# Moving the one-hot marks, a group of table loads and the first candidate products ahead of other start-up work in a DLRM tower

## The edit

On the DMA queue, the two halves of w2 move behind the first ids row and the five tables. On TensorE, the candidates of quarter 0 move from between the 19th and the 20th V matmul to ahead of the first. On DVE, the marks of quarter 0 move ahead of the clearing of `diag` and ahead of the small steps that make the mask; the clearing moves behind these steps, and the fetch of quarter 0 moves ahead of the first group of products. The marks of quarter 1 move behind that group.

```diff
--- before.py
+++ after.py
@@ -22,7 +22,6 @@
 OF, NF, RP = 13, 5, 10
 ROWS = {13: 1250, 14: 1000, 15: 1000, 16: 1250, 17: 1000}
 NA = 125
-FETCH_AHEAD = 7
 assert all(n % RP == 0 and n // RP <= NA for n in ROWS.values())
 
 
@@ -227,9 +226,6 @@
             sp.dma_start(w1_sb[:], w1).then_inc(w1_in, 16)
             sp.dma_start(cols_sb[:], columns).then_inc(cols_in, 16)
             sp.dma_start(marks_sb[:], marks).then_inc(marks_in, 16)
-            for i in range(2):
-                ls = slice(i * F // 2, (i + 1) * F // 2)
-                sp.dma_start(w2_sb[:, ls], w2_t[:, ls]).then_inc(w2_in[i], 16)
             for q in range(NQ):
                 sp.dma_start(ids_row[:, q].rearrange("a (f s) -> a f s", f=NF),
                              bass.AP(ids_of.tensor, ids_of.offset + q * P, [[0, NA], [B, NF], [1, P]])).then_inc(row_in[q], 16)
@@ -237,6 +233,9 @@
                     for f in range(NF):
                         n = ROWS[OF + f] // RP
                         sp.dma_start(table_sb[0:n, f], tables[OF + f].rearrange("(a b) k -> a (b k)", b=RP)).then_inc(tables_in, 16)
+                    for i in range(2):
+                        ls = slice(i * F // 2, (i + 1) * F // 2)
+                        sp.dma_start(w2_sb[:, ls], w2_t[:, ls]).then_inc(w2_in[i], 16)
             sp.dma_start(wt1[:], w_top1[0:2 * P].rearrange("(c p) n -> p c n", p=P)).then_inc(mlp_in, 16)
             sp.dma_start(wt2[:], w_top2.rearrange("(c p) n -> p c n", p=P)).then_inc(mlp_in, 16)
             sp.wait_ge(padded, 2)
@@ -296,14 +295,13 @@
                     nc.tensor.matmul(candidates(q, f), hot[0:n, q, f * P:(f + 1) * P], table_sb[0:n, f],
                                      start=True, stop=True).then_inc(candidates_filled, 1)
 
+            candidates_of(0)
             pe.wait_ge(pairs_built, 1)
             pe.wait_ge(squares_laid, 1)
             pe.wait_ge(w2_in[0], 16)
             for l in range(F):
                 if ORDER[l] >= F // 2:
                     pe.wait_ge(w2_in[1], 16)
-                if l == F - FETCH_AHEAD:
-                    candidates_of(0)
                 if l >= 4:
                     pe.wait_ge(v_out, l - 3)
                 nc.tensor.matmul(bank[l % 4][:, 0:NCOL], w2_sb[:, ORDER[l], :], w1_pairs[:],
@@ -599,17 +597,11 @@
                                                at(w1_flat, j * F + f, (1, nf), (F, nj)), ALU.add)
             last.then_inc(pairs_built, 1)
 
-            for i in range(2):
-                nc.vector.memset(diag[:, i], 0.0).then_inc(cleared, 1)
-            nc.vector.memset(at(prods[0], ONES, (NP, SQ), (1, 1)), 1.0)
-            dve.wait_ge(cleared, 2)
-            for g in range(NG):
-                nc.vector.memset(diag[g * SQ:(g + 1) * SQ, :, :, F, g], 1.0)
-
             def marks_of(q):
 
                 dve.wait_ge(row_in[q], 16)
                 if q == 0:
+                    dve.wait_ge(pairs_built, 1)
                     dve.wait_ge(squares_laid, 1)
                 else:
                     dve.wait_ge(hot_ready, q)
@@ -620,6 +612,7 @@
 
             dve.wait_ge(ids_in, 16)
             dve.wait_ge(marks_in, 16)
+            marks_of(0)
             nc.vector.tensor_copy(low_f[:], idx[:, :, OF:OF + NF].rearrange("p q f -> p f q")).then_inc(mask_steps, 1)
             dve.wait_ge(mask_steps, 1)
 
@@ -744,10 +737,16 @@
                                at(vmat, V0 * NCOL + XCOL, (NUV, NA2), (1, NU), (NCOL, NV)))
                 last.then_inc(v_folded, 1)
 
-            marks_of(0)
+            for i in range(2):
+                nc.vector.memset(diag[:, i], 0.0).then_inc(cleared, 1)
+            nc.vector.memset(at(prods[0], ONES, (NP, SQ), (1, 1)), 1.0)
+            dve.wait_ge(cleared, 2)
+            for g in range(NG):
+                nc.vector.memset(diag[g * SQ:(g + 1) * SQ, :, :, F, g], 1.0)
+
+            fetch(0)
+            first_group(0)
             marks_of(1)
-            first_group(0)
-            fetch(0)
             second_group(0)
             last_group(0)
             fold_v(False)
```

## The computation

```python
e = jnp.stack([tbl_0[ids[:, 0]], ..., tbl_25[ids[:, 25]]], axis=1)      # 512 x 26 x 32
x1 = einsum('bik,bjk,hij->bhk', e, e, W1) + b1[None, :, None]           # W1: 128 x 26 x 26
x2 = einsum('bik,bjk,hij->bhk', x1, e, W2) + b2[None, :, None]          # W2: 128 x 128 x 26
z = jnp.sum(concatenate([x1, x2], axis=1), axis=-1)                     # 512 x 256
h = jnp.concatenate([z, dense_ctx], axis=1)                             # 512 x 272
h = maximum(h @ W_top1 + b_top1, 0)
h = maximum(h @ W_top2 + b_top2, 0)
y = h @ W_top3                                                          # 512 x 1
```

## Where the time went without the edit

| what | value |
|---|---|
| measured time, median of 3 | 165.89 us (164.99 to 167.16) |
| the profiled execution's own time | 163.82 us |
| span of the profiled execution | 162.3 us |
| busy: PE (matmul) | 131.0 us, 81% |
| busy: PEld (weight load) | 115.0 us, 71% |
| busy: DVE | 94.6 us, 58% |
| busy: ACT | 93.1 us, 57% |
| busy: POOL | 93.9 us, 58% |
| chain that ended last | PE 50%, ACT 20%, SP queue 11%, DMA 7%, DVE 5%, issue 4% |

### Its profile

How to read it: one execution, slowest core, us unless ns; L and a number is a source line. 1 busy time by engine, 2 the same in 40 slices (tenths; PEclk the granted TensorE clock), 3 DMA queues, 4 the chain that set the end, 5 groups by cost and what they waited for, 6 DMA issues and landing times.

```text
span 162.3 us, 3831 instructions
## 1 busy us (share of the span) xinstructions
PE 131.0 (81%) x1598; PEld 115.0 (71%) x1598; DVE 94.6 (58%) x214; ACT 93.1 (57%) x168; POOL 93.9 (58%) x92
## 2 busy tenths in 40 slices
PE   0089995910299897994999998999999779999993
PEld 0056653600299776993999998799989679998992
DVE  0788349999999299999945953692597000000000
ACT  3126740599745537799334699736389974462031
POOL 6777777787787877877787777778760000000000
PEclk9999997895579999999599999999999999999999
DMA  4995557811000411000101231001041000013000
GB/s 102 324 177 163 113 103 174 200 29 14 8 12 18 99 32 18 12 10 11 19 11 16 48 77 23 13 16 16 12 85 32 8 4 0 4 31 68 14 0 1
DMA packets 10168, 8.60 MB, mean 53 GB/s; under 512 B 3165, under 2 KB 8967, under 8 KB 10152
## 3 DMA queue, kind: packets, MB, share of 16 engines
q1 hardware_dynamic: 7464, 6.99, 15.9%
q0 software_dynamic: 2688, 1.38, 7.3%
HBM read 6.59 MB, written 0.00 MB: 41 GB/s over the span
## 4 chain that ended last, share of the span: by engine, by line
PE 50%; ACT 20%; SPq 11%; DMA 7%; DVE 5%; issue 4%
PE bank L347 16%; PE bank L331 10%; ACT diag L513 8%; DMA ids_row<-in_ids_of 6%; ACT diag L523 6%; SPq L239 5%; PE bank L296 4%; PE bank L368 4%; PE bank L416 4%; SPq L257 3%; PE bank L309 3%; PE bank L392 2%; PE bank L394 2%; PE bank L393 2%; ACT v_or_prod L507 1%
## 5 line engine op out<-in xcount | busy, mean ns | idle before, releaser
L276 POOL DMA_INDIRECT emb<-in_tbl,idx x84 | 92.3, 1099 | 26.1 <-issue 25.3
L309 PE MATMUL bank<-w_pairs,sums 128*128 128x352 f32 x52 | 18.7, 524 | 8.7 <-DMA sums<-in_w_t 8.7
L368 PE MATMUL bank<-sums,wgt 128*128 128x128 f32 x208 | 24.3, 277 | 1.1 <-ACT wgt L563 0.8
L368 PEld LDWEIGHTS bank<-sums,wgt 128*128 128x128 f32 x208 | 23.5, 192 | 2.2 <-ACT sums L462 1.2
L347 PE MATMUL bank<-diag,prod 128*64 128x108 f32 x256 | 15.4, 275 | 10.7 <-ACT diag L523 10.7
L462 ACT ACTIVATE sums<-bank 128x432 f32<-128x432 f32 x32 | 17.0, 532 | 11.9 <-PE bank L347 11.7
L309 PEld LDWEIGHTS bank<-w_pairs,sums 128*128 128x128 f32 x52 | 11.5, 224 | 15.5 <-issue 11.4
L347 PEld LDWEIGHTS bank<-diag,prod 128*64 128x64 f32 x256 | 13.4, 148 | 11.9 <-issue 11.7
L536 ACT ACTIVATE v_or_prod<-bank 128x352 f32<-128x352 f32 x26 | 12.0, 463 | 16.4 <-PE bank L309 13.9
L768 DVE TENSOR_SCALAR h_sb<-bank,cols_sb 128x128 f32<-128x128 f32 x1 | 0.3, 350 | 32.9 <-PE bank L424 32.9
L513 ACT ACTIVATE diag<-emb_t 32x512 f32<-32x512 f32 x16 | 18.6, 1164 | 0.1
(11 more groups left out here) (86 smaller groups left out, 187.6 us busy)
## 6 DMA issues: line engine op xcount, KB each, us to landing
sums<-in_w_t SPq DMA_DIRECT2D x2, 832.0 KB, 6.7
emb<-in_tbl,idx POOLq DMA_INDIRECT x84, 3.0
sums<-sums_raw SPq DMA_DIRECT2D x8, 160.0 KB
ids_row<-in_ids_of SPq DMA_DIRECT2D x4, 312.5 KB
wt<-in_W_top SPq DMA_DIRECT2D x2, 512.0 KB, 7.6
gram<-sums_raw SPq DMA_DIRECT2D x40, 8.0 KB
table_sb<-in_tbl SPq DMA_DIRECT2D x3, 125.0 KB
w_sb<-in_w SPq DMA_DIRECT2D x1, 338.0 KB, 3.2
```

Source lines behind the costliest of these rows:

```text
L276: nc.gpsimd.indirect_dma_start(out=emb[:, q, f * K:(f + 1) * K], out_offset=None, in_=tables[ORDER[f]], in_offset=bass.IndirectOffsetOnAxi ...
L309: nc.tensor.matmul(bank[l % 4][:, 0:NCOL], w2_sb[:, ORDER[l], :], w1_pairs[:], start=True, stop=True).then_inc(v_filled, 1)
L368: nc.tensor.matmul(z2_bank[:, 0:P], wgt1[:, l, :], sums1[:, l, :], start=(l == 0), stop=False)
```

## Measured

New time over old: 1.0449, so slower.

| | before | changed kernel |
|---|---|---|
| measured time, median of 4 | 165.44 us (164.23 to 167.16) | 171.91 us (171.06 to 172.47) |
| ratio | | 1.0449, 95% interval 1.0388 to 1.0511: slower |
| profiled execution | 163.82 us, span 162.3 us | 172.47 us, span 170.9 us |

The account below looks back on a forecast made before the run. Bound by a start-up chain: V's matmuls, ScalarE's copies, laying of quarter 0. Row 7.7, mask steps 10.6, clearing 18.7, V 20.2, laying 37.1 instead of 33.3 us, 3.8 later, gave 169.7 us, range 167.3 to 172.0.

Parts of the forecast that it names:

- one wall, the candidates: Ahead of V on TensorE: the fifth candidate waits for DVE's first mask, behind the clearing, and holds V to about 20.2 us.
- The chain: At the kernel's start: clearing, first mask, fifth candidate, V's matmuls and copies, then ScalarE's laying of quarter 0 near 37.1 us.
- DVE's other work for quarter 0 would not bind: Start of quarter 0: DVE's products and fold end no later than the laying, so nothing is hidden and nothing recovered.
- the landing of the ids row: On the DMA queue at the start: the first ids row lands behind w1 at 7.7 us.
- The prediction's sum: From w1's issue to the laying: row 7.7, mask steps 10.6, clearing 18.7, V's start 20.2, laying 37.1 us.
- two landings of 3.2 us in a row: On the DMA queue: w1, issued at 1.27 us, then the ids row of about its size, take 3.2 us each.
- the predicted lengths: On DVE and TensorE before V: mask steps and marks 2.9 us, clearing 8.1 us, V's start at about 20.2 us.
- w2 and the tables land well before 20 us: On the DMA queue at the start: both are there well before V's forecast start at about 20.2 us.
- a slow start of V after a pause: At V's start on TensorE: the slow pace after a pause adds about 1.2 us.
- 16.9 were allowed: V's start to the laying: 26 matmuls 15.2 us, slow pace about 1.2 us, last copy half a microsecond.
- 3.8 us were forecast: Laying of quarter 0 on ScalarE: starts near 37.1 us instead of 33.3, 3.8 us later, with nothing recovered.

## Afterwards

### Why the prediction had the direction right and the size too small

**The cause of the outcome.** The kernel took 171.91 us instead of 165.44 because of where V now stands. V is the group of 26 matmuls at the head of the start-up chain; ScalarE copies each result, and behind the last copy it lays out the embeddings of quarter 0, on which TensorE waits. V now stands behind the five candidate products (the marks times the tables), and these behind the ids row, the tables and DVE's clearing of diag and its first mask. V's start moved from 8.74 to 23.45 us, 14.7 us later. Without its old stop of 5.5 us in the middle, and at an even pace (15.55 us of matmuls instead of 18.70), it then ran through, which gave back 8.6 us. ScalarE's laying of quarter 0 began at 39.40 instead of 33.30 us, 6.1 us later, and TensorE took up that quarter 6.2 us later (49.76 against 43.60). Nothing behind that gave it back.

**Two walls in front of V.** The prediction saw one wall, the candidates. There is a second: w2, which V multiplies, now lands near 19.5 us because it stands behind the tables on the queue. With the candidates moved behind the fourth V matmul, V started at 19.18 us and the kernel took 171.9 us, no faster. With w2 alone put ahead again, the ids row was there only at 15.67 us, V started at 28.41 us and the kernel took 177.55 us. With both put back, V started at 9.02 us and the kernel took 167.09 us. Either wall by itself holds V to 19 us or later.

**The chain: held in its order.** The prediction said that the fifth candidate would still wait for the mask, that the mask would wait for the clearing, and that the laying would follow V's last copy at once. The trace shows all three (a mask at 22.26 us right behind the clearing, the fifth candidate at 22.81, the laying right behind the last copy). That DVE's other work for quarter 0 would not bind was right as well.

**The step that failed: the landing of the ids row, and of the tables behind it.** The prediction's sum took two landings of 3.2 us in a row, since the row has about w1's size, and put the row at 7.7 us. It was there at 11.2 us, 3.5 us later; mask steps, clearing and fifth candidate then followed in about the predicted lengths, and V started at 23.45 instead of 20.2 us. Bytes were the wrong measure. The kernel before had shown it: its chain has the ids row of quarter 1, as large and in the same 512-byte pieces, at 10.23 us from issue to landing. From 4.6 to 8.5 us the queues moved 77 GB/s, where they had gone at 361 GB/s with w2 before. With the row read in 125 pieces of 2,560 bytes instead of 625 of 512 bytes, it was there at 8.89 us and the kernel took 168.91 us. In three kernels with the small pieces it was there between 10.65 and 11.20 us, so the pieces make about 2 of the 3.5 us; the rest is not explained. With the row written to 128 instead of 125 partitions it was there at 10.89 us, inside that spread.

The Trainium skill (DMA: Bandwidth & Descriptors, Why a DMA increments its semaphore by 16 and not by 1) says that a load is split over the largest number of DMA engines up to 16 that divides the outermost dimension of its source and of its destination, which is 5 for 125 partitions. No row here shows the number of engines; what was measured is that 128 partitions did not bring this row in earlier.

**"w2 and the tables land well before 20 us": no term for them, and a path nearly as long as the clearing's.** The tables were complete at 17.5 us and w2's second half near 21.8. TensorE, idle until then, took 4.63 us for the first four candidates, where the same four had taken 2.32 us before, straight behind matmuls of V. With the clearing put behind the fetch, TensorE had the tables at 16.96 us, went through all five candidates without a stop, and V started at 22.45 us, 5.5 us behind the tables; in the changed kernel it was 5.95 us. So the clearing holds V by about 0.5 us, and the ratio to before went only from 1.0449 to 1.0403, with intervals that overlap. An estimate from these figures: behind tables at 17.5 us V could not have started before 23.0, even with the row at 7.7 us. Both paths had to be shorter: the larger pieces brought the row to 8.89 and the tables to 15.39 us, and V started at 21.13; with the row on 128 partitions the tables alone came earlier (15.19 us), and V started at 23.05.

**A second error went the other way.** The sum added 1.2 us for a slow start of V after a pause. TensorE had been at work on the candidates from 17.50 to 22.13 us and stood idle for only 0.69 us, and all 26 copies went at 15.26 / 26 = 0.587 us. From V's start to the laying it took 15.95 us, where 16.9 were allowed. Together 3.25 us too little and 0.95 us too much leave the laying 2.3 us later than forecast (39.4 against 37.1), and that is most of the miss in the time: 3.8 us were forecast and 6.5 measured, of which the laying carries 6.1.

**What stays open.** The new order on DVE by itself ended V's copies 2 us earlier but made the laying wait for DVE's second turn of products, 34.32 against 33.30 us. Whether that costs time is not settled: that kernel took 167.09 us, and seven executions of the kernel before went from 161.54 to 167.57 us. Why the tables landed 2.3 us earlier behind a row on 128 partitions is not explained either.

### What to carry to other kernels

Before work that has a stop in it is moved to the head of an in-order engine, write down for each of its inputs when it lands and which other engine's queue makes it; the work behind it inherits the latest of them. Here V started 14.7 us later, for a stop of 5.5 us and 3.1 us of pace. Where the orders on two engines or queues are changed together, undo each alone as well as both: moving only the candidates back behind V's start, or only w2 back ahead, gave nothing (171.9 and 177.55 us), and only both together brought the time back near the start (167.09 us). Don't size a DMA by its bytes beside another DMA of other pieces. Look in the trace for the same transfer, as the ids row of the next quarter here (10.23 us), and compare the lengths of the contiguous pieces and what stands ahead of it in the queue.

### What the runs showed of the hardware that was not expected

- The ids row of 312.5 KB in 512-byte pieces took 8.26 us from issue to landing, where w1's 338 KB took 3.2 us. With pieces of 2,560 bytes it was there about 2 us earlier. The Trainium skill (DMA: Bandwidth & Descriptors, Specifications) gives 512 bytes as the smallest transfer at line rate; here the same bytes came earlier in pieces above that size, and the measurement decides.
- V's pace on TensorE went with how long the engine had stood idle just before. After 0.69 us of idle time V's first 3.5 us had a granted clock of 1.00 (2.4 GHz), and its copies came 0.587 us apart. With the ids row on 128 partitions TensorE stood idle for 2.58 us; the same stretch had 0.50 (1.2 GHz), and the first three copies came 1.17 us apart. In that kernel the tables came 2.3 us earlier, so the candidates were done earlier and the idle time before V grew. With w2 put ahead, after 2.53 us of idle time, the first three copies were 1.17 us apart as well, though the profile's row shows a granted clock of 1.00 for that stretch; read the pace beside the clock.
